# Unread products in TensorE's waits, seven PSUM banks, an earlier second x, one local mask, and new orders

### What does this kernel compute?

```python
x = x + 0.5 * ffn(layernorm(x))          # two layers, each as below
x = x + attn(layernorm(x))               # 16 heads of 8, causal, T = 256
x = x + 0.5 * ffn(layernorm(x))          # the same two layers again

def layer(x):                            # 8 heads of 64
    q, k, v = split(shift_token(x) @ wqkv)
    q, k = l2norm(q) * qs, l2norm(k) * ksc
    q, k = rotary_xpos(q, k)
    # local attention: windows of 64 that see themselves and the window before
    # masked: i < j, i > j + 64, and keys ahead of the first window
    x = x + local_attention(q, k, v) @ wo
    a, g = split(layernorm(shift_token(x)) * lg + lb) @ w1 + b1
    return x + (a * gelu(g)) @ w2 + b2
```

### What was edited?

- `BANKS` goes from 8 to 7, and the eighth PSUM bank becomes `unread`. `UNREAD` words in TensorE's text, 125 products in 49 places, stand ahead of steps: before the step's waits TensorE issues so many products of a 128 x 512 bf16 tile of zeros into that bank. Nothing reads them. 13 stand before the first step, ahead of its wait for the identity.
- The second sequence's x is loaded on ScalarE's DMA queue as its first transfer, where it was second on SyncE's queue. The v columns of the first weights move from ScalarE's queue to SyncE's.
- The local mask is kept as one tile per half (first window and general) and not once per token tile. GpSimd makes the general one and copies from it into the first. The bf16 identity is a copy that ScalarE makes of the f32 one.
- VectorE's clears of the full attention's values, `spaced`, `o_t` and `hidden` move from the start to a step `CLEAR` later in its order. GpSimd's full masks and the clearing of the padding become steps of their own in its order.
- The orders of all engines and the banks of all steps are written anew.

```diff
-BANKS = 8
+BANKS = 7
...
 PE_TEXT = """
-STATE.1.0.0.0.0 STATE.0.0.0.0.1 Q.1.0.3.0.0 COLS.0.0.0.0.2 Q.1.0.0.0.3 Q.1.0.2.0.2 Q.1.0.1.0.1 FOLD.0.0.0.0.4
...
+UNREAD.0.0.0.0.13 STATE.1.0.0.0.0 UNREAD.0.0.0.0.3 STATE.0.0.0.0.1 UNREAD.0.0.0.0.3 Q.1.0.0.0.0 Q.1.0.2.0.1 Q.1.0.1.0.2
...
+FOLD.0.0.1.0.4 FOLD.0.0.0.0.0 Q.0.0.1.0.2 R.1.0.0.0.5 FOLD.0.0.2.0.4 UNREAD.0.0.0.0.2 R.1.0.1.0.6 UNREAD.0.0.0.0.2
+R.1.0.2.0.1 S.1.1.0.0.56 UNREAD.0.0.0.0.6 R.1.0.3.0.3 UNREAD.0.0.0.0.1 T.1.1.0.0.6 UNREAD.0.0.0.0.1 S.1.1.1.0.31
...
+LNH.1.4.0.0.0 T.0.3.2.0.3 T.0.3.3.0.1 V.0.3.0.0.4 V.0.3.1.0.3 LNT.1.4.0.0.0 V.0.3.0.2.0 UNREAD.0.0.0.0.1 V.0.3.1.2.0
+WO.0.4.0.0.4 W1.1.4.0.0.0 LNH.0.4.0.0.4 W1.1.4.1.0.3 W1.1.4.2.0.1 W2.1.4.0.0.2 LNT.0.4.0.0.4 UNREAD.0.0.0.0.6
+W1.0.4.2.0.2 W1.0.4.1.0.4 LNT.1.4.1.0.1 W1.0.4.0.0.3 QF.1.4.3.0.0 QF.1.4.0.0.1 QF.1.4.2.0.3 QF.1.4.1.0.2 W2.0.4.0.0.4
+UNREAD.0.0.0.0.2 S.1.5.2.0.132 UNREAD.0.0.0.0.4 S.1.5.0.0.6542 LNT.0.4.1.0.1 VALF.1.4.0.0.0 UNREAD.0.0.0.0.3
+S.1.5.1.0.5306 QF.0.4.1.0.2 QF.0.4.3.0.1 QF.0.4.0.0.5 QF.0.4.2.0.0 VALF.0.4.0.0.3 MT.1.5.1.1.6 MT.1.5.0.1.4
+UNREAD.0.0.0.0.4 E.1.5.0.0.36 UNREAD.0.0.0.0.2 S.0.5.1.0.2051 E.1.5.1.0.34 UNREAD.0.0.0.0.1 E.1.5.2.0.60
...
-LOAD.0.0.0.0.0 LOAD.0.0.1.0.0 LOAD.0.0.2.0.0 LOAD.0.0.5.0.0 LOAD.0.0.7.0.0 LOAD.0.0.8.0.0 LOAD.0.0.11.0.0 LOAD.0.0.9.0.0
+LOAD.0.0.0.0.0 LOAD.0.0.2.0.0 LOAD.0.0.4.0.0 LOAD.0.0.5.0.0 LOAD.0.0.7.0.0 LOAD.0.0.8.0.0 LOAD.0.0.11.0.0 LOAD.0.0.9.0.0
...
-        mask_local = sb("mask_local", [P, 2, TILES, P], BF16)
+        mask_local = sb("mask_local", [P, 2, P], BF16)
+        zeros = sb("zeros", [P, 512], BF16)
...
         banks = [psum(f"bank{n}") for n in range(BANKS)]
+        unread = psum("unread")
...
             def make_masks_local():
                 nonlocal n
-                nc.gpsimd.memset(ident_b[:], 0.0)
-                nc.gpsimd.memset(mask_local[:], 0.0).then_inc(cleared, 1)
+                general, first = mask_local[:, 1:2], mask_local[:, 0:1]
+                nc.gpsimd.memset(general, 0.0).then_inc(cleared, 1)
                 n += 1
                 pool.wait_ge(cleared, n)
-                select(ident_b[:], 0, -1, 1, ALU.not_equal, 1.0)
                 for rows in (slice(0, HALF), slice(HALF, P)):
-                    both = mask_local[rows].rearrange("p o b j -> p (o b) j")
-                    select(both, 0, 1, -1, ALU.is_ge, MASKED)
-                    select(both, WINDOW, -1, 1, ALU.is_ge, MASKED)
-
-                nc.gpsimd.memset(mask_local[:, 0, 0, 0:WINDOW], MASKED).then_inc(sems["masked"], 1)
+                    select(general[rows], 0, 1, -1, ALU.is_ge, MASKED)
+                    select(general[rows], WINDOW, -1, 1, ALU.is_ge, MASKED)
+
+                nc.gpsimd.memset(first[:, :, 0:WINDOW], MASKED)
+                nc.gpsimd.tensor_copy(first[:, :, WINDOW:P], general[:, :, WINDOW:P]).then_inc(sems["masked"], 1)
...
+            act.dma_start(x_sb[1][:], x_dram[1]).then_inc(x_loaded[1], 16)
+            cols = slice(INNER, 2 * INNER)
+            act.dma_start(raw_qkv[:, 0, cols], a["L0_ffn_wqkv"][0, :, cols]).then_inc(entry_loaded[1], 16)
...
+            act.wait_ge(cleared, 2)
+            nc.scalar.activation(ident_b[:], ident[:], ACT.Copy)
...
+            def clear():
+
+                nc.vector.memset(val_full[:], 0.0).then_inc(zeroed, 1)
+                nc.vector.memset(spaced[:], 0.0)
+                for k in range(SETS):
+                    nc.vector.memset(o_t[k][:, :, 0:T + 2:T + 1], 0.0)
+                for k in range(HIDDEN):
+                    nc.vector.memset(hidden[:, k, :, 0:T + 2:T + 1], 0.0)
+                    nc.vector.memset(hidden[HALF:P, k, HC - 1, 1:T + 1], 1.0)
...
+            nc.vector.memset(zeros[:], 0.0).then_inc(zeros_set, 1)
...
-            pe.wait_ge(cleared, 2)
+            pe.wait_ge(zeros_set, 1)
             for step, part in PE_ORDER:
+                for _ in range(UNREAD.get((step, part), 0)):
+                    nc.tensor.matmul(unread[:], zeros[:, 0:P], zeros[:], start=True, stop=True)
+                if (step, part) == PE_ORDER[0]:
+                    pe.wait_ge(cleared, 2)
                 for name, reached in PE_NEEDS.get((step, part), {}).items():
                     pe.wait_ge(sems[name], reached)
```

More of the change, by code:

```diff
@@ L143 @@
[L143 to L147, removed]
@@ new lines @@
+LNH.1.2.0.0.3 T.0.1.3.0.1 UNREAD.0.0.0.0.2 T.0.1.0.0.2 V.0.1.1.0.4 LNT.1.2.0.0.3 T.0.1.1.0.6 V.0.1.1.2.0 W1.1.2.0.0.1
+V.0.1.0.0.6 W1.1.2.1.0.4 W1.1.2.2.0.2 V.0.1.0.2.0 W2.1.2.0.0.1 WO.0.2.0.0.6 Q.1.2.0.0.1 LNH.0.2.0.0.6 Q.1.2.3.0.2
+Q.1.2.1.0.4 VAL.1.2.1.0.3 Q.1.2.2.0.5 UNREAD.0.0.0.0.3 LNT.0.2.0.0.6 VAL.1.2.0.0.1 W1.0.2.0.0.4 W1.0.2.1.0.1
+W1.0.2.2.0.6 UNREAD.0.0.0.0.2 W2.0.2.0.0.1 R.1.2.0.0.6 UNREAD.0.0.0.0.2 Q.0.2.0.0.1 R.1.2.1.0.4 Q.0.2.1.0.2 Q.0.2.3.0.0
+VAL.0.2.1.0.5 VAL.0.2.0.0.3 Q.0.2.2.0.4 R.1.2.3.0.1 R.1.2.2.0.3 S.1.3.0.0.65 S.1.3.1.0.13 UNREAD.0.0.0.0.5 T.1.3.0.0.5
@@ new lines @@
+E.0.5.3.0.30 OT.1.6.0.0.4 E.0.5.2.0.61 E.0.5.1.0.52 WOF.1.6.0.0.4 E.0.5.4.0.31 V.0.5.0.0.2 V.0.5.1.0.6 E.0.5.5.0.53
+UNREAD.0.0.0.0.1 STATE.1.6.0.0.0 V.0.5.1.2.0 V.0.5.0.2.0 V.0.5.2.0.3 V.0.5.3.0.5 V.0.5.2.2.0 Q.1.6.2.0.0 V.0.5.3.2.0
+Q.1.6.0.0.6 OT.0.6.0.0.5 Q.1.6.1.0.3 WOF.0.6.0.0.5 Q.1.6.3.0.2 VAL.1.6.0.0.0 VAL.1.6.1.0.5 UNREAD.0.0.0.0.10
+STATE.0.6.0.0.0 UNREAD.0.0.0.0.4 R.1.6.0.0.0 Q.0.6.0.0.2 Q.0.6.1.0.3 VAL.0.6.0.0.6 R.1.6.1.0.0 Q.0.6.2.0.5 R.1.6.2.0.1
+S.1.7.0.0.40 R.1.6.3.0.1 Q.0.6.3.0.2 VAL.0.6.1.0.6 S.1.7.1.0.31 UNREAD.0.0.0.0.1 T.1.7.0.0.0 UNREAD.0.0.0.0.3
@@ new lines @@
+R.0.6.1.0.4 UNREAD.0.0.0.0.2 T.1.7.1.0.5 T.1.7.2.0.1 R.0.6.0.0.0 V.1.7.0.0.4 S.0.7.0.0.50 T.1.7.3.0.3 R.0.6.2.0.6
+V.1.7.1.0.1 R.0.6.3.0.3 V.1.7.0.2.0 V.1.7.1.2.0 S.0.7.1.0.63 WO.1.8.0.0.1 UNREAD.0.0.0.0.2 LNH.1.8.0.0.1 T.0.7.0.0.3
+T.0.7.2.0.0 T.0.7.1.0.4 T.0.7.3.0.6 V.0.7.0.0.3 LNT.1.8.0.0.1 V.0.7.1.0.0 V.0.7.0.2.0 W1.1.8.1.0.1 W1.1.8.2.0.6
+V.0.7.1.2.0 W1.1.8.0.0.4 WO.0.8.0.0.1 W2.1.8.0.0.4 LNH.0.8.0.0.1 UNREAD.0.0.0.0.4 Q.1.8.0.0.4 VAL.1.8.0.0.6 Q.1.8.2.0.0
+Q.1.8.1.0.1 LNT.0.8.0.0.6 UNREAD.0.0.0.0.4 W1.0.8.0.0.4 Q.1.8.3.0.6 R.1.8.0.0.3 W1.0.8.2.0.5 W1.0.8.1.0.4 VAL.1.8.1.0.1
@@ new lines @@
+R.1.8.1.0.0 UNREAD.0.0.0.0.3 S.1.9.0.0.50 W2.0.8.0.0.4 UNREAD.0.0.0.0.3 R.1.8.3.0.4 Q.0.8.1.0.0 Q.0.8.2.0.6 Q.0.8.0.0.3
+VAL.0.8.1.0.2 Q.0.8.3.0.1 R.1.8.2.0.0 T.1.9.0.0.2 VAL.0.8.0.0.4 S.1.9.1.0.3 T.1.9.1.0.5 UNREAD.0.0.0.0.3 V.1.9.0.0.6
+R.0.8.1.0.5 R.0.8.0.0.4 T.1.9.2.0.3 V.1.9.0.2.0 S.0.9.0.0.54 R.0.8.2.0.2 T.1.9.3.0.0 UNREAD.0.0.0.0.2 V.1.9.1.0.2
+R.0.8.3.0.0 UNREAD.0.0.0.0.1 T.0.9.1.0.5 V.1.9.1.2.0 S.0.9.1.0.30 T.0.9.0.0.4 WO.1.10.0.0.5 V.0.9.0.0.4 LNH.1.10.0.0.5
+T.0.9.2.0.0 T.0.9.3.0.3 UNREAD.0.0.0.0.1 V.0.9.1.0.0 V.0.9.0.2.0 LNT.1.10.0.0.5 UNREAD.0.0.0.0.1 V.0.9.1.2.0
@@ L203 @@
-V.1.9.0.3.0 V.1.9.1.3.0 X.0.9.3.1.0 T.0.9.2.1.0 T.0.9.3.1.0 V.0.9.0.3.0 V.0.9.1.3.0 LNT.1.10.0.1.0 TABLE.0.0.0.0.2
+READY.0.0.2.0.0 READY.0.0.0.0.0 STATE.1.0.0.1.0 SPLIT.1.0.0.0.0 STATE.0.0.0.1.0 READY.0.0.4.0.0 Q.1.0.0.1.0
+SPLIT.0.0.0.0.0 Q.1.0.2.1.0 Q.1.0.1.1.0 VAL.0.0.0.1.0 Q.1.0.3.1.0 Q.0.0.3.1.0 VAL.1.0.1.1.0 VAL.1.0.0.1.0 Q.0.0.0.1.0
+Q.0.0.2.1.0 VAL.0.0.1.1.0 READY.0.0.17.0.0 READY.0.0.10.0.0 READY.0.0.14.0.0 READY.0.0.7.0.0 READY.0.0.18.0.0
+READY.0.0.12.0.0 R.1.0.0.1.0 R.1.0.1.1.0 READY.0.0.8.0.0 Q.0.0.1.1.0 TABLE.0.0.0.0.1 X.1.1.0.1.0 R.1.0.3.1.0 R.1.0.2.1.0
@@ new lines @@
+X.1.1.1.1.0 T.1.1.0.1.0 R.0.0.2.1.0 T.1.1.1.1.0 X.1.1.2.1.0 X.1.1.3.1.0 T.1.1.2.1.0 R.0.0.1.1.0 T.1.1.3.1.0 R.0.0.3.1.0
+R.0.0.0.1.0 V.1.1.0.3.0 READY.0.0.21.0.0 V.1.1.1.3.0 X.0.1.2.1.0 X.0.1.3.1.0 X.0.1.0.1.0 T.0.1.2.1.0 T.0.1.3.1.0
+X.0.1.1.1.0 LNT.1.2.0.1.0 T.0.1.0.1.0 T.0.1.1.1.0 V.0.1.1.3.0 TABLE.0.0.0.0.2 W1.1.2.0.1.0 W1.1.2.1.1.0 W1.1.2.2.1.0
+V.0.1.0.3.0 SPLIT.1.2.0.0.0 Q.1.2.0.1.0 Q.1.2.3.1.0 Q.1.2.1.1.0 Q.1.2.2.1.0 LNT.0.2.0.1.0 VAL.1.2.0.1.0 W1.0.2.0.1.0
+W1.0.2.1.1.0 W1.0.2.2.1.0 SPLIT.0.2.0.0.0 Q.0.2.0.1.0 R.1.2.0.1.0 VAL.1.2.1.1.0 Q.0.2.1.1.0 R.1.2.1.1.0 Q.0.2.3.1.0
@@ new lines @@
+VAL.0.2.1.1.0 VAL.0.2.0.1.0 Q.0.2.2.1.0 R.1.2.3.1.0 R.1.2.2.1.0 TABLE.0.0.0.0.1 X.1.3.0.1.0 X.1.3.1.1.0 X.1.3.2.1.0
+T.1.3.0.1.0 T.1.3.1.1.0 R.0.2.0.1.0 R.0.2.1.1.0 X.1.3.3.1.0 T.1.3.2.1.0 R.0.2.3.1.0 T.1.3.3.1.0 R.0.2.2.1.0 X.0.3.1.1.0
+V.1.3.0.3.0 X.0.3.0.1.0 V.1.3.1.3.0 X.0.3.2.1.0 X.0.3.3.1.0 T.0.3.0.1.0 T.0.3.1.1.0 T.0.3.2.1.0 T.0.3.3.1.0 V.0.3.0.3.0
+V.0.3.1.3.0 LNT.1.4.0.1.0 TABLE.0.0.0.0.2 W1.1.4.0.1.0 W1.1.4.1.1.0 W1.1.4.2.1.0 LNT.0.4.0.1.0 LNT.1.4.1.1.0
+W1.0.4.2.1.0 W1.0.4.1.1.0 W1.0.4.0.1.0 QF.1.4.3.1.0 QF.1.4.0.1.0 QF.1.4.2.1.0 QF.1.4.1.1.0 LNT.0.4.1.1.0 VALF.1.4.0.1.0
@@ new lines @@
+QF.0.4.1.1.0 QF.0.4.0.1.0 QF.0.4.2.1.0 QF.0.4.3.1.0 VALF.0.4.0.1.0 TABLE.0.0.0.0.1 Y.1.5.3.0.0 Y.1.5.0.0.0 Y.1.5.1.0.0
+Y.1.5.4.0.0 Y.1.5.2.0.0 Y.1.5.5.0.0 Y.1.5.9.0.0 V.1.5.0.1.0 Y.1.5.7.0.0 Y.1.5.10.0.0 V.1.5.1.1.0 Y.1.5.6.0.0 Y.1.5.8.0.0
+Y.1.5.11.0.0 V.1.5.3.1.0 V.1.5.2.1.0 Y.0.5.3.0.0 Y.0.5.0.0.0 Y.0.5.9.0.0 OT.1.6.0.1.0 Y.0.5.2.0.0 Y.0.5.1.0.0
+Y.0.5.4.0.0 Y.0.5.5.0.0 Y.0.5.10.0.0 Y.0.5.7.0.0 V.0.5.0.1.0 Y.0.5.6.0.0 V.0.5.1.1.0 Y.0.5.8.0.0 Y.0.5.11.0.0
```

(64 more changed lines are left out.)

148 lines of the change are left out of this document (24 added, 124 removed).

### Where does the old version spend its time?

One profiled execution on the slowest core, in us unless ns is written; L12 is line 12 of the kernel. 1 busy time (PEld: TensorE's weight loads), 2 busy tenths in 40 slices (PEclk: granted clock), 3 DMA queues, 4 the chain that ended last, 5 costly groups with the idle time before them and its releaser, 6 DMA issues.

```text
span 275.7 us, 6972 instructions; the slowest of 8 cores (268.7 to 275.7 us)
## 1 busy us (share of the span) xinstructions
PE 230.0 (83%) x2607; PEld 179.3 (65%) x2607; DVE 201.2 (73%) x446; ACT 177.2 (64%) x523; POOL 124.8 (45%) x142
## 2 busy tenths in 40 slices
PE   0299668898987899987979998679898899599995
PEld 0177457685755688885855565467787576489785
DVE  5798699855999945677696365989955599975553
ACT  0659377993569996354635369349889357989542
POOL 7699986051989801220000003977900189970110
PEclk9999779999999999996665699979999999979999
...
DMA packets 7122, 7.99 MB, mean 29 GB/s; under 512 B 889, under 2 KB 4786, under 8 KB 7090
## 3 DMA queue, kind: packets, MB, share of 16 engines
...
## 4 chain that ended last, share of the span: by engine, by line
PE 41%; POOL 22%; DVE 16%; ACT 9%; issue 8%; DMA 3%; POOLq 0%; SPq 0%; ACTq 0%; DVEq 0%
POOL sums L968 10%; PE bank L1492 6%; ACT probs L1090 4%; PE bank L1689 4%; PE bank L1640 4%; PE bank L1539 4%; POOL parts L980 3%; PE bank L1557 3%; PE bank L1589 3%; PE bank L1753 3%; DMA x_sb<-in_L_attn_x_dram 3%; PE bank L1608 2%; PE bank L1524 2%; POOL parts L974 2%; PE bank L1727 2%
## 5 line engine op out<-in xcount | busy, mean ns | idle before, releaser
L960 POOL TENSOR_TENSOR rstd<-rstd,neg_half 128x2 f32<-128x2 f32 x14 | 10.1, 724 | 120.5 <-DVE rstd L1346 120.5
L968 POOL TENSOR_TENSOR sums<-sums,neg_half 128x8 f32<-128x8 f32 x32 | 55.8, 1743 | 2.7
L1090 ACT ACTIVATE probs<-bank,neg_max 128x128 f32<-128x128 f32 x128 | 45.5, 395 | 2.3 <-DVE neg_max L1282 2.3
L1390 DVE TENSOR_TENSOR parts<-bank,rope 128x1024 f32<-128x1024 f32 x32 | 38.5, 1213 | 0.0
L1753 PE MATMUL bank<-ident,parts 128*128 128x128 f32 x128 | 22.0, 301 | 11.0 <-POOL parts L980 7.1
L1090 ACT ACTIVATION_READ_ACCUMULATOR probs<-bank,neg_max 128x1 f32 x128 | 30.1, 235 | 0.0
L1753 PEld LDWEIGHTS bank<-ident,parts 128*128 128x128 f32 x128 | 15.5, 153 | 16.3 <-issue 10.2
L1156 ACT ACTIVATE squares<-bank 128x512 f32<-128x512 f32 x32 | 18.6, 610 | 10.8 <-PE bank L1492 10.4
L1282 DVE TENSOR_REDUCE neg_max<-bank 128x4 f32<-128x512 f32 x32 | 21.0, 685 | 5.8 <-PE bank L1557 5.7
L1492 PE MATMUL bank<-wqkv_hi,h_hi 128*128 128x512 f32 x48 | 21.4, 447 | 3.1 <-ACT h_hi L1139 2.9
L1589 PE MATMUL bank<-ident,probs 128*128 128x128 f32 x128 | 20.8, 294 | 2.9 <-ACT probs L1090 2.8
...
## 6 DMA issues: line engine op xcount, KB each, us to landing
...
```

Source lines behind the costliest of these rows:

```text
L968: nc.gpsimd.tensor_tensor(sums[:, u], sums[:, u], neg_half[:], ALU.pow).then_inc(sems["norms_ready"], 1)
L1090: last = nc.scalar.activation(probs[:, u, row], bank[:, P * n:P * (n + 1)], ACT.Exp, bias=neg_max[:, u, row:row + 1], accum_out=prob_sum[: ...
L1390: nc.vector.tensor_tensor(parts[:, u].rearrange("p o (h d) -> p o h d", d=LOCAL_D), bank[:].rearrange("p (o h d) -> p o h d", o=1, d=LOCAL ...
```

### How long did it take before?

| what | value |
|---|---|
| median of 3 runs | 277.37 us (275.61 to 291.14) |
| the profiled execution's own time | 277.66 us |
| its span on the slowest core (7) | 275.7 us |
| spans of cores 0 to 7 | 272.7, 274.8, 272.7, 272.1, 268.7, 274.5, 269.5, 275.7 us |
| mean granted TensorE clock of cores 0 to 7 | 0.931, 0.932, 0.944, 0.944, 0.956, 0.938, 0.956, 0.926 |
| busy on core 7: TensorE, VectorE, ScalarE, GpSimd | 230.0, 201.2, 177.2, 124.8 us |
| chain that ended last: TensorE, GpSimd, VectorE, ScalarE, issue, DMA | 41, 22, 16, 9, 8, 3% |
| longest part of that chain at the entry | the load of x, 7.23 us, landed at 8.44 us |

### What was expected?

The prediction took TensorE at half clock to bind the kernel from 126 to 156 us. Clock 13 less, entry masks about 3, x loads perhaps 1, against 2 back for overrun and seven banks: -15, so 277.4 becomes 262.5 us, between 254 and 271.

### Faster or slower?

Run time went down by 5.2%.

The change makes the kernel faster: 261.78 us (median of 4, 261.76 to 265.67) against 277.49, a ratio of 0.9484 with a 95% interval of 0.9385 to 0.9583. The profiled execution is the one of 265.67 us: on core 1 a load of scales landed only at 13.92 us, and its span is 263.9; the other seven lie at 257.6 to 258.4. In some executions of any of these kernels a group of cores shows a lower granted clock than the rest and the time is longer; the ratios leave those executions out. (The text holds 45 words for the 125 products, not the 49 places named above.)

A forecast was written before the change was run, and what follows sets the result against it.

The forecast's parts named there:

- TensorE at half clock binds the full attention, and the products lift the clock: From 126 to 156 us TensorE, at clock 0.50, binds the kernel; products filling its planned waits may keep 1.00.
- A microsecond at half clock cost about 0.4: Core 4, some 24 us at half clock against 41, is 7.0 us shorter, so about 0.4 us for each.
- 13 us less by the clock: At clock 1.00, up to 6 from 144 to 156 us, about 5 from that stretch's other 18, about 2 from short stretches.
- 11 were to come from halving TensorE's time in the full attention: From 126 to 156 us: up to 6 off the 12 us of 144 to 156, about 5 off the other 18.
- A cost of 2 us for the products' overrun and the seventh bank: Each wait can overrun by part of a product; with seven banks in place of eight, 2 us back.
- The entry, 4 us: At the entry, about 3 us less by identity and local mask, perhaps 1 more by loading both x tiles at once.
- the 3 us forecast: GpSimd's 4.8 us of identity and local mask at the entry should become 2, so about 3 less.
- Products of at most 0.40 us, 50 us in all: 125 products of at most 0.40 us each, at most 50 us, where TensorE idles for 45.7 in all.
- the feared third of them on the critical path: Strongest counter-case: 42 products outside TensorE's waits cost 17 us, the clock still falls once: 280 us; slower 0.03.

### Why the prediction came out right, and which of its steps did not

The forecast was 262.5 us and 261.8 was measured, but two terms of its sum were off by 5 to 6 us each and cancelled: the number owes this to luck. The main cause of the gain is the clock: the unread products keep TensorE at 2.4 GHz, above all in the full attention, where it ran at 1.2 GHz before. Without them the new kernel took 273.0 us at best, against 261.8 with them. Device times:

| | old orders, old entry | new orders, old entry | new orders, new entry |
|---|---|---|---|
| no products | 276.3 to 277.7 us | not measured | 273.0 us at best, 278.6 to 288.8 in four of five executions |
| products inside the waits | 269.2 us (88 of them) | 265.2 us (125) | 261.8 us (125) |

Read along one path, 276.7 us became 269.2 by the full clock, 265.2 by the new orders and banks, and 261.8 by the loads and masks of the entry: 7.5, 4.0 and 3.4 us (8.0, 2.9 and 3.5 by the median spans of the cores). The forecast had 13 for the clock, 4 for the entry, a cost of 2 for products and banks, and nothing for the orders. The path matters: taken out of the new kernel the products are worth 11 us and not 7.5.

- **TensorE at half clock binds the full attention, and the products lift the clock: right.** The clock there went from 0.50 to 1.00, and the stretch from the last feed-forward ahead of the full attention to the first norm behind it from 57.9 to 52.7 us (medians of the cores). With only the 23 products of that stretch it took 52.7 again; with the 102 others alone it took 58.6 us on the best core, and with none 59.0. By the Trainium skill, "TensorE: Matmul & The Clock Gate", section "Part 1: The HAM clock gate", a gate passes 4 of 8 or 8 of 8 pulses, by how busy the array has lately been. The trace agrees in the levels 0.50 and 1.00, and in the falls, which came as TensorE waited (busy for 2.4 of the 4 us ahead of the fall at 126 us on core 7). It doesn't agree if busy is read off the profile's busy time: on that core TensorE was busy for 16.0 of the 16 us from 140 to 156, and the clock stayed at 0.50.
- **"A microsecond at half clock cost about 0.4", so 13 us less by the clock: this step failed in its size.** With the old orders kept and 88 products in their waits, the clock was 0.99 to 1.00 and the kernel went from 276.7 to 269.2 us: 7.5 us. The median span fell by 8.0 us for some 30 us less at half clock, so 0.27 each. The 0.4 was read off two cores, 7.0 us apart, that differ in more than the clock: their first norms already started 1.6 us apart (7.95 and 9.52 us), long before the recorded clock fell on either, and without that it is 0.32. Of the 13 us, 11 were to come from halving TensorE's time in the full attention of core 7; that core shrank there from 61.4 to 53.3 us with the 88, and the median core from 57.9 to 53.3. At full clock other work holds more of the chain: TensorE's part of it fell from 45.3 to 24.6 us, but VectorE's, row maxima and stacking above all, rose from 10.9 to 21.3.
- **A cost of 2 us for the products' overrun and the seventh bank, and nothing for the new orders: the missing term.** With the old loads and masks and the full clock, old orders took 269.2 us and new ones 265.2, so 4.0 less, products' overrun and lost bank included. The largest part lies in the second pair of local layers, whose stretch went from 52.0 to 48.3 us (medians of the cores), where TensorE had waited 3.6 us for GpSimd's rotary work before, 3.3 of it at once, and then 0.4. The first pair and the stretch behind the full attention give 1 us each; the entry is 2.7 longer with the same loads and masks, and the end 1 longer. The seventh bank, the later clears and the orders were not tried apart.
- **The entry, 4 us: right but for its size.** With loads and masks as before and all else new, the kernel took 265.2 us, so they are worth 3.4 in the new orders. The mask's part is probably smaller than the 3 us forecast, as GpSimd waited for VectorE behind it, for 1.0 us even with the long mask; loads and masks were not tried apart.
- **Products of at most 0.40 us, 50 us in all: too dear.** The 0.40 was the median of the products it was read from, and the most was 592 ns. Each of the 125 is 379 ns long (median), but they start 0.22 us apart at full clock. TensorE's busy time rose only from 230.0 to 242.3 us, since the rest of its work is shorter at full clock. On the chain that ended last they hold 1.5 to 6.5 us (5 to 22 products) by core, and the two cores with 1.5 are less than 1 us shorter than the others, the one with the late load apart. So the feared third of them on the critical path, 42 products and 17 us, did not come about. Where they stand costs more than their number: 84 products, several behind the waits for their banks, gave 273.2 us, 88 at the same steps ahead of the waits 269.2.

That the new orders gain only 3 us without the products belongs to the first cause: at half clock they are the slower ones in the full attention, 59.0 us against 57.6 on cores of the same mean clock, and up to 65.8 on the cores of the same execution (279.3 us) where the clock stayed low for longer.

What stays open: the 88 and the 125 products don't stand at the same places, so a part of the 4.0 us can be placement. Why the clock stays low for longer on some cores, and why it doesn't come back while TensorE is busy, was not taken apart.
